# Two chunks at a time through softplus and the gates of the controller

### What is the reference?

```
def _inl(ctrl, xs, vs, mu):
    a, b, g = jnp.split(ctrl, 3, axis=-1)
    v_next = sigmoid(a) * vs - softplus(b) * (xs - mu)
    x_next = xs + 0.1 * sigmoid(g) * v_next
    return x_next, v_next
for _ in range(2):
    ctx = concatenate([integrated, v], -1)
    x_sh, v_sh = _inl(gelu(ctx @ shared_w1 + b) @ shared_w2 + b, integrated, v, mu)
    ctrl = _experts(...)              # gelu(ctx @ w1[e] + b1[e]) @ w2[e] + b2[e] of the chosen two
    x_r, v_r = ...                    # _inl(ctrl, ...) summed with the routing weights
    x_next, v_next = sw * x_sh + (1 - sw) * x_r, sw * v_sh + (1 - sw) * v_r
    halt = sigmoid(gelu(integrated @ halt_w1 + b) @ halt_w2 + b)
    integrated, v = integrated + halt * (x_next - integrated), v + halt * (v_next - v)
```

### What was edited?

The loops over chunks that follow the hidden units go in pairs. ScalarE does softplus of two chunks and then the sigmoids of both, with one table preload for a pair; VectorE does softplus and scaling of both and then both state steps; TensorE does the soft parts of both and then the gates of both. The operations themselves, their tiles and banks stay.

```diff
@@ -722,10 +722,12 @@
             for it in range(2):
                 for c in range(NC):
                     gelus(it, c)
-                for c in range(NC):
+                for c in range(0, NC, 2):
                     nc.scalar.preload_act_table_set("natural_log_exp_and_others")
                     softplus(it, c)
+                    softplus(it, c + 1)
                     sigmoids(it, c)
+                    sigmoids(it, c + 1)
             for c in range(NC):
                 for m in range(2):
                     act.wait_ge(refine_psum, 2 * c + m + 1)
@@ -1057,10 +1059,12 @@
             for it in range(2):
                 for c in range(NC):
                     mask_first(it, c)
-                for c in range(NC):
-                    softplus(it, c)
-                    (scale_second if it else scale_first)(c)
-                    (second_step if it else first_step)(c)
+                for c in range(0, NC, 2):
+                    for d in (c, c + 1):
+                        softplus(it, d)
+                        (scale_second if it else scale_first)(d)
+                    for d in (c, c + 1):
+                        (second_step if it else first_step)(d)
 
             for c in range(NC):
                 xc = x[:, c * TC:(c + 1) * TC, :].rearrange("p t f -> p (t f)")
@@ -1434,9 +1438,11 @@
             for it in range(2):
                 for c in range(NC):
                     hidden_units(it, c)
-                for c in range(NC):
+                for c in range(0, NC, 2):
                     soft_parts(it, c)
+                    soft_parts(it, c + 1)
                     gate_parts(it, c)
+                    gate_parts(it, c + 1)
             pe.wait_ge(fb2_ready, 1)
             for c in range(NC):
                 pe.wait_ge(state_ready, NC + c + 1)
```

### What does the profiler show before the change?

One profiled execution on the slowest core, in us unless ns is written; L12 is line 12 of the kernel. 1 busy time (PEld: TensorE's weight loads), 2 busy tenths in 40 slices (PEclk: granted clock), 3 DMA queues, 4 the chain that ended last, 5 costly groups with the idle time before them and its releaser, 6 DMA issues.

```text
span 716.7 us, 9544 instructions
## 1 busy us (share of the span) xinstructions
PE 568.7 (79%) x3162; PEld 339.4 (47%) x3172; DVE 426.1 (59%) x1018; ACT 302.3 (42%) x622; POOL 174.1 (24%) x186
## 2 busy tenths in 40 slices
PE   3526887887866989999999999986853489999990
PEld 2302343443334324444444444444753378989990
DVE  3957687776226576777534765776676223444443
ACT  1602555456534755445444424433521144444440
POOL 2373001010040092000670000002057613323331
PEclk9955698679567999999999999999885579999995
DMA  7598950000059100000000000041001279999966
GB/s 236 148 186 176 178 65 2 2 2 3 1 190 338 56 1 0 0 1 0 0 1 0 0 1 0 2 128 3 1 23 49 93 216 301 305 295 294 330 228 183
DMA packets 53240, 72.36 MB, mean 101 GB/s; under 512 B 11244, under 2 KB 41268, under 8 KB 52772
## 3 DMA queue, kind: packets, MB, share of 16 engines
q1 hardware_dynamic: 50200, 66.81, 33.1%
q0 software_dynamic: 2272, 4.69, 1.9%
q10 hardware_dynamic: 720, 0.27, 0.2%
HBM read 59.59 MB, written 22.08 MB: 114 GB/s over the span
## 4 chain that ended last, share of the span: by engine, by line
PE 52%; DVE 15%; DMA 12%; SPq 6%; POOL 6%; issue 6%; ACT 4%; POOLq 0%; ACTq 0%; DVEq 0%
PE psum L1408 19%; PE psum L1291 5%; DVE negmax L854 5%; DMA wb<-in_wall_dram 4%; PE psum L1278 3%; DMA sorted_y<-yb,xb 3%; POOL hidden L604 3%; PE psum L1397 3%; PE psum L1405 2%; PE psum L1399 2%; POOL sorted_x L617 2%; PE psum L1581 2%; DMA ks<-stacked 2%; ACT probs L661 1%; DMA x<-in_x_dram 1%
## 5 line engine op out<-in xcount | busy, mean ns | idle before, releaser
L1408 PE MATMUL psum<-hidden,ew 128*128 128x512 f32 x320 | 143.8, 592 | 0.5
L661 ACT ACTIVATE probs<-psum 128x512 f32<-128x512 f32 x128 | 70.3, 595 | 62.1 <-PE psum L1278 61.4
L854 DVE TENSOR_REDUCE negmax<-psum 128x4 f32<-128x1024 f32 x64 | 76.5, 1217 | 32.8 <-PE psum L1255 32.7
L1408 PEld LDWEIGHTS psum<-hidden,ew 128*128 128x128 f32 x320 | 60.7, 190 | 71.8 <-issue 70.7
L1213 DVE SCALAR_TENSOR_TENSOR gated<-psum,wb,silu_g 128x128 f32<-128x128 f32 x156 | 43.9, 344 | 76.3 <-ACT silu_g L790 63.7
L1581 PE MATMUL psum<-xbT,wb 128*128 128x128 f32 x624 | 80.0, 283 | 6.4 <-DMA wb<-in_wall_dram 6.4
L1581 PEld LDWEIGHTS psum<-xbT,wb 128*128 128x128 f32 x624 | 75.3, 197 | 8.9 <-DMA wb<-in_wall_dram 8.7
L604 POOL TENSOR_TENSOR hidden<-unmasked,chosen 128x512 f32<-128x512 f32 x32 | 48.7, 1541 | 111.2 <-ACT unmasked L697 110.2
L790 ACT ACTIVATE silu_g<-psum,wb 128x128 f32<-128x128 f32 x156 | 44.6, 368 | 66.7 <-PE psum L1581 66.5
L1278 PE MATMUL psum<-qs,ks 50*128 50x256 bf16 x256 | 52.1, 325 | 18.1 <-ACT probs L661 14.7
L1255 PE MATMUL psum<-ks,qs 48*128 48x256 bf16 x256 | 44.5, 338 | 26.2 <-DMA ks<-stacked 14.3
(11 more groups left out here) (221 smaller groups left out, 888.2 us busy)
## 6 DMA issues: line engine op xcount, KB each, us to landing
wb<-in_wall_dram SPq DMA_DIRECT2D x39, 516.0 KB, 4.5
wb<-in_wall_dram SPq DMA_DIRECT2D x39, 256.0 KB, 4.7
sorted_x<-in_slots_dram SPq DMA_DIRECT2D x1, 9815.0 KB, 33.1
stacked<-parts SPq DMA_DIRECT2D x8, 384.0 KB, 5.0
qs<-stacked SPq DMA_DIRECT2D x8, 384.0 KB, 7.4
ks<-stacked SPq DMA_DIRECT2D x8, 384.0 KB, 9.2
xb<-sorted_x SPq DMA_DIRECT2D x39, 65.0 KB, 3.5
ctxT<-in_ctxT_dram SPq DMA_DIRECT2D x2, 1024.0 KB, 7.1
```

The costliest lines, as they stand in the source:

```text
L661: nc.scalar.activation(probs[:, g % 2, h % 4, :, :], s2[n % 2].rearrange("p (k q) -> p k q", k=2), ACT.Exp, scale=float(HD) ** -0.5).then_ ...
L854: nc.vector.tensor_reduce(negmax[:, p].rearrange("p h q -> p (h q)"), psum[:, i:i + 2, :].rearrange("p h (q k) -> p (h q) k", q=2), AX.X, ...
L1408: last = nc.tensor.matmul(dst, ew2[:, j, cols], hidden[:, k - 1, j, c, :], start=False, stop=(j == 3))
```

### How fast was the old version?

| what | us |
|---|---|
| median of 3 runs | 714.83 |
| lowest and highest | 710.10, 718.81 |
| the profiled execution's own time | 718.81 |
| its span | 716.7 |
| PE busy | 568.7 (79%) |
| DVE busy | 426.1 (59%) |
| ACT busy | 302.3 (42%) |
| POOL busy | 174.1 (24%) |

### What was expected?

The prediction took TensorE to bound the controller stage and counted nothing for the removed table loads. Bank waits of 4.4 us and 2.2 us, 6.6 us in all, took 714.8 us to 721 us, range 714 to 727.

### What happened to the run time?

Slower: a run takes 0.68% more time than it did.

| | before | after |
|---|---|---|
| median | 713.07 us (18 runs) | 717.32 us (18 runs) |
| lowest and highest | 708.03, 718.81 | 713.89, 722.38 |
| the profiled execution's own time | 718.81 | 722.34 |
| its span | 716.7 | 720.5 |
| ACT busy | 302.3 | 291.7 |

The ratio of after to before is 1.0068, with a 95% interval of 1.0044 to 1.0093: slower by 3.1 to 6.6 us. ScalarE did 10.6 us less, and the kernel took longer. The profiled execution of the changed kernel counts as a slow run and is not among its 18, but in the stage compared here the granted clock is 1.00 in both traces.

What follows compares the result with a forecast made beforehand.

Steps and rivals of the forecast that it cites:

- TensorE bounds the stage: Controller stage: TensorE busy 14.95 of 15 us at full granted clock, gaps between weight loads being issue, not waits.
- the eight table loads that are gone are worth nothing: ScalarE, controller stage: 8 of 16 table loads go, 10.3 us in all, counted as nothing because ScalarE would wait for TensorE.
- The strongest way to the other side: ScalarE's table loads hold up bank releases: all 10.3 us return, about 704.5 us; faster by over 1% had chance 0.05.
- the second chunk's soft parts wait for a bank that VectorE frees behind the third capping: Soft parts of each pair: TensorE waits about 1.1 us for VectorE's second uncapping, four pairs, 4.4 us.
- the second chunk's gates wait for the halt sigmoid behind the first chunk's state: Gates in iteration 2: TensorE waits about 1.1 us for the bank, twice, 2.2 us; in iteration 1 the wait just vanishes.
- The sum of 6.6 us: Controller stage: all added TensorE waits together, 6.6 us, going to the kernel's end because nothing there has slack.
- 4.4 us for the soft banks: Soft parts: a wait of about 1.1 us on TensorE's weight load, once for each of four pairs.
- 2.2 us for the halt gate: Second chunk's gates, iteration 2: a TensorE wait of about 1.1 us, twice.
- The time of 721 us: Whole kernel: predicted time after the change, from 714.8 us before, range 714 to 727.
- The chance of 0.40 for slower by over 1%: Whole kernel: 0.40 for slower by over 1%, beside 0.55 for within 1% and 0.05 for faster by over 1%.

### Why was the prediction right, and where its sum was not?

The cause of the slowdown is six new waits of TensorE for banks, in a stage in which TensorE had no time to spare. They make the controller stage 4.05 us longer, and the kernel is slower by 3.1 to 6.6 us. With both kinds of waits taken away and the pairs kept, the stage took 206.29 us against 206.25 us before, and the kernel 1.0005 times the time before.

- That TensorE bounds the stage: right. It was busy for at least 205.75 of 206.25 us, and for 206.48 of 210.30 us after the change, at full granted clock both times.
- That the eight table loads that are gone are worth nothing: right. ScalarE was busy for 10.5 us less in the stage and nothing came of it. In the other direction, 16 more loads in the kernel before, 20.5 us, left the stage at 206.25 us: they took the place of 20.4 us of waiting for VectorE. The strongest way to the other side, that all 10.3 us come back and the time falls to 704.5 us, is refuted by this. The Trainium skill, "ScalarE: Activation LUTs", section "Rules for kernel authors", advises to group by table set and do all of one set before switching. The change does that; the trace has the switches halved, and the runs have the kernel 0.68% slower. The switches fell into time in which ScalarE waited anyway, and the pairs brought the waits of TensorE.
- That the second chunk's soft parts wait for a bank that VectorE frees behind the third capping, once a pair, 1.1 us on the weight load: right in place, count and cause. There were four waits, of 1.11 us (three) and 1.05 us beyond the usual spacing of weight loads. When these parts went to other banks the waits vanished and the stage took 207.58 us in place of 210.30. When VectorE did the uncapping ahead of the third capping, three of them vanished and the fourth shrank, on the same three banks, and the stage took 207.68 us: the bank was late for its place in VectorE's order, not for want of banks.
- That the second chunk's gates wait for the halt sigmoid behind the first chunk's state, in iteration 2 alone, twice, 1.1 us on the weight load: right in place, count and cause. They were 1.05 us each, and gone with a second halt buffer, with which the stage took 209.03 us.
- The sum of 6.6 us is where it failed. Its two terms, 4.4 us for the soft banks and 2.2 us for the halt gate, were mis-sized: they measured 2.72 us and 1.27 us. I read the waits off the weight loads and put them down in full as time of the stage. But the weight loads run ahead of their matmuls: in the kernel before, one of an expert part starts at 408.56 and its matmul at 408.98, and one of a shared part at 407.70 and its matmul at 408.13. After a wait the load and the matmul start together (both at 279.60), so that the lead of 0.43 us is used up before the matmuls lose anything: 1.11 - 0.43 = 0.68 us, and 1.05 - 0.43 = 0.62 us, against 0.68 and 0.64 us measured for one wait of each kind. Four times 0.68 and twice 0.64 make 4.0 us. The Trainium skill, "TensorE: Matmul & The Clock Gate", section "Step-by-step: what each phase is for", says that TensorE can pull weight loads ahead of running matmuls; the trace agrees, with 0.43 us here.
- The time of 721 us was 3.7 us above the median of 717.32 us: 2.55 us by these two terms, and the rest mostly because the three runs of the kernel before that it started from had a median of 714.83 us, while the 18 have 713.07 us. The chance of 0.40 for slower by over 1% hung on the same terms.

### What carries over to other kernels?

Eight table loads fewer, 10.3 us of ScalarE's time, were worth nothing here because ScalarE waited soon behind them anyway, 35.5 us for the capping alone between 270 and 470 us; such waits can be read before anything is changed. Where one engine is full, as TensorE was here, a regrouping on the others is to be read bank by bank: for each part that the full engine writes, who frees the bank, and what the freeing engine does first. And a wait of 1.11 us seen on a weight load cost the matmuls 0.68 us, what exceeds the load's lead, so price it from start to start of the matmuls. Last, a small gap of a full engine may be a missing record, as the 0.5 us before the change most likely were: compare the counts of matmuls and weight loads.

### What did the runs show of the hardware?

A switch of ScalarE's table took 1.28 us, with no further time beside it. In the kernel before, between a Ln and a Sigmoid:

```profile
408.85 0.63 ACT L708 ACTIVATE soft<-soft 128x512 f32<-128x512 f32 x1
...
409.50 1.28 ACT L720 ACT_TABLE_LOAD   x1
...
410.79 0.69 ACT L720 ACTIVATE halt<-psum,hb 128x512 f32<-128x512 f32 x1
```

The load starts 0.02 us after the Ln ends, and the sigmoid 0.01 us after the load. With two more loads ahead of each chunk's softplus, three in a row started 1.28 to 1.29 us apart (396.39, 397.68, 398.97), again at once behind the operation before them (395.77 + 0.60 = 396.37). The Trainium skill, "ScalarE: Activation LUTs", section "What ACT_TABLE_LOAD costs", puts a drain of about 1.38 us on top of each switch to a different set; no such time is to be seen beside the switches here, and the measurement decides.
